# Nested TensorE loop, and the narrow tile of a pairwise-product network as 64x64 products

### Which function is being tuned?

```python
def _L0_rec_ref(inputs, W0, W1):      # inputs (512, 32, 32), W0 (1024, 128), W1 (4096, 128)
    b, n, k = inputs.shape
    x = inputs
    res = []
    for W in (W0, W1):
        prev = x.shape[1]
        z = jnp.einsum('bhd,bmd->bhmd', inputs, x).reshape(b, n * prev, k)
        x = jnp.einsum('bpd,pj->bjd', z, W)
        res.append(x)
    return jnp.sum(jnp.concatenate(res, axis=1), axis=-1)      # (512, 256)
```

### What does the change do?

TensorE's program becomes two nested loops: an outer one over the two halves, whose first inner turn makes the staged products in the first half and, in the second, the natural products and the first output, cut into four parts. The narrow tile, until now 8 matmuls of 128 rows, 48 outputs and 128 columns, becomes 16 of 64 rows, 48 outputs and 64 columns, in two PSUM banks. The room for that comes from the accumulator, which shares a bank with t2. ScalarE squares the corner cells; GpSimd copies x into xe, ahead of its xb loads.

```diff
+        t1_ps = [... nc.psum_tensor(f"t1_ps{k}", [P, 2, 512], F32) ... for k in range(2)]
         t2_ps = [... nc.psum_tensor(f"t2_ps{k}", [P, 512], F32) ... for k in range(2)]
-        te_ps = ctx.enter_context(nc.psum_tensor("te_ps", [P, 512], F32))
-        acc_ps = ctx.enter_context(nc.psum_tensor("acc_ps", [P, 512], F32))
+        te_ps = ctx.enter_context(nc.psum_tensor("te_ps", [P, 2, 512], F32))
+        acc_ps = t2_ps[1]
         cube_ps = [acc_ps, t2_ps[0]]
...
         @block.gpsimd
-            for o in range(OCTS):
-                ...
-                    pool.wait_ge(te_done, o - RING + 1)
-                ... four xb loads
+            def copy_x(o):
+                if o % PART_OCTS == 0:
+                    pool.wait_ge(x_loaded[o // PART_OCTS], 16)
+                pool.tensor_copy(xe[o % 2][:, :, 0:FIELDS], x[:, o * OCT:(o + 1) * OCT, :]).then_inc(xe_copied, 1)
+
+            for o in range(RING):
+                pool.wait_ge(xb_cleared, o + 1)
+                load_xb(o)
+            copy_x(0)
+            copy_x(1)
+            for o in range(OCTS - 2):
+                pool.wait_ge(te_done, o + 1)
+                if o + 2 not in LATER:
+                    copy_x(o + 2)
+                if o + RING < OCTS:
+                    load_xb(o + RING)
+                if o + 1 == CHUNK_OCTS:
+                    for later in LATER:
+                        copy_x(later)
...
         @block.vector, products(o)
                 if o >= 2:
-                    dve.wait_ge(t1_done, 2 * (o - 1))
-                    dve.wait_ge(t2_done, o - 1)
+                    dve.wait_ge(t1_done, o - 1)
                 ... z1
+                if o >= 2:
+                    dve.wait_ge(t2_done, o - 1)
                 ... z2
-                corners = ...
-                if o >= 2:
-                    dve.wait_ge(te_done, o - 1)
-                dve.tensor_tensor(xe[r][:, :, FIELDS:X_COLS]..., corners, corners, ALU.mult).then_inc(ze_made, 1)
...
         @block.scalar
-            def copy_x(o):
+            def square_corners(o):
                 ...
-                act.activation(xe[o % 2][:, :, 0:FIELDS], x[:, o * OCT:(o + 1) * OCT, :], ACT.Copy).then_inc(xe_copied, 1)
+                act.activation(xe[o % 2][:, :, FIELDS:X_COLS]..., corners, ACT.Square).then_inc(ze_made, 1)
...
         @block.tensor, second_tile
+                if r == 1:
+                    pe.wait_ge(acc_copied, more // 2 + ACC_CREDIT)
...
         narrow_tile
                 for i in range(QUAD):
-                    for side in range(2):
-                        g = side * QUAD + i
-                        batches = te_ps[side * 64:side * 64 + X_COLS, :].rearrange("p (q i n) -> p q i n", q=2, i=QUAD)
-                        last = pe.matmul(batches[:, :, i, :], xe[r][:, g, :],
-                                         xb[rb][:, :, g, :], start=True, stop=True, tile_position=(0, side * 64))
+                    for row in range(2):
+                        rows = slice(row * 64, row * 64 + 64)
+                        for side in range(2):
+                            g = side * QUAD + i
+                            last = pe.matmul(te_ps[side * 64:side * 64 + X_COLS, row, i * 64:(i + 1) * 64], xe[r][rows, g, :],
+                                             xb[rb][rows, 2 * row:2 * row + 2, g, :],
+                                             start=True, stop=True, tile_position=(row * 64, side * 64))
...
+            def between_part(part):
+                if part == 0:
+                    natural_products()
+                elif part == 1:
+                    first_sums(0, range(0, 20))
+                elif part == 2:
+                    first_sums(0, range(20, FIELDS))
+                    second_sums(0, range(0, 8))
+                else:
+                    second_sums(0, range(8, HALF))
+                    last_sums(0)
...
-            with pe.Fori(0, 1 + CHUNK_OCTS // RING) as turn:
-                for k in range(RING):
-                    with pe.If(turn < 1):
-                        staged_part(k)
-                    with pe.Else():
-                        cubes(k, turn // 2)
-            natural_products()
-            output(0)
-            for o in range(CHUNK_OCTS, OCTS):
-                cubes(o, 0)
-            output(1)
+            with pe.Fori(0, CHUNKS) as chunk:
+                with pe.Fori(0, 1 + CHUNK_OCTS // RING) as turn:
+                    for k in range(RING):
+                        with pe.If(turn < 1):
+                            with pe.If(chunk < 1):
+                                staged_part(k)
+                            with pe.Else():
+                                between_part(k)
+                        with pe.Else():
+                            cubes(k, chunk * (CHUNK_OCTS // RING) + turn // 2)
+            first_sums(1, range(FIELDS))
+            second_sums(1, range(HALF))
+            last_sums(1)
```

More of the change, by code:

```diff
@@ L45, with k42_kernel @@
 PARTS = (0, 6, 12, 18, STAGED)
-def k30_kernel(nc, x_dims, w0_turned, w0_rows, w1, out):
+def k42_kernel(nc, x_dims, w0_turned, w0_rows, w1, out):
     with ExitStack() as ctx:
@@ L89, in k30_kernel @@
         out_sb = sb("out_sb", [P, 2, CHUNK_B])
-        t1_ps = [ctx.enter_context(nc.psum_tensor(f"t1_ps{k}", [P, 512], F32)) for k in range(4)]
+        t1_ps = [ctx.enter_context(nc.psum_tensor(f"t1_ps{k}", [P, 2, 512], F32)) for k in range(2)]
         t2_ps = [ctx.enter_context(nc.psum_tensor(f"t2_ps{k}", [P, 512], F32)) for k in range(2)]
-        te_ps = ctx.enter_context(nc.psum_tensor("te_ps", [P, 512], F32))
-        acc_ps = ctx.enter_context(nc.psum_tensor("acc_ps", [P, 512], F32))
+        te_ps = ctx.enter_context(nc.psum_tensor("te_ps", [P, 2, 512], F32))
+        t1_banks = [t1_ps[k][:, row, :] for k in range(2) for row in range(2)]
+        te_banks = [te_ps[:, row, :] for row in range(2)]
+        acc_ps = t2_ps[1]
         cube_ps = [acc_ps, t2_ps[0]]
-        staged_ps = [te_ps] + t1_ps + t2_ps
-        natural_ps = [t1_ps[0], t1_ps[1], t2_ps[0], t1_ps[2], t1_ps[3], t2_ps[1], te_ps]
+        staged_ps = te_banks + t1_banks + [t2_ps[0][:, :], t2_ps[1][:, :]]
+        NATURAL_T1, NATURAL_T2, NATURAL_TE = (0, 1, 3, 4), 2, (5, 6)
+        natural_ps = [t1_banks[0], t1_banks[1], t2_ps[0][:, :], t1_banks[2], t1_banks[3]] + te_banks
         d_row1 = nc.dram_tensor("d_row1", (P, FIELDS, J), F32, kind="Internal").ap()
@@ L160, in k30_kernel @@
         NEAR_STORES, EXTRA_STORES, GRAM_LOADS = 8, 4, 8
-        T1_BANKS, T2_BANKS, TE_BANKS = 4, 2, 1
+        T1_CREDIT, T2_CREDIT, TE_CREDIT, ACC_CREDIT = 2, 2, 1, 1
         LATER = (CHUNK_OCTS, CHUNK_OCTS + 1)
@@ L269, in store_te @@
             def store_te(c):
-                sp.wait_ge(te_free, TE_BANKS + CHUNK_OCTS * (c + 1))
+                sp.wait_ge(te_free, TE_CREDIT + CHUNK_OCTS * (c + 1))
                 for side in range(2):
@@ L301, in store_out @@
                 sp.dma_start(out[J:2 * J, cols], out_sb[:, 0, :]).then_inc(out_stored, 16)
-                sp.wait_ge(acc_copied, c + 1)
+                sp.wait_ge(acc_copied, ACC_CREDIT + c + 1)
                 sp.dma_start(out[0:J, cols], out_sb[:, 1, :]).then_inc(out_stored, 16)
@@ L342, in _, with load_xb @@
                 pool.memset(xb[r][:, :, :, :], 0.0).then_inc(xb_cleared, 1)
-            for o in range(OCTS):
+            def load_xb(o):
                 r = o % RING
                 cols = slice(o * OCT * FIELDS, (o + 1) * OCT * FIELDS)
-                if o < RING:
-                    pool.wait_ge(xb_cleared, o + 1)
-                else:
-                    pool.wait_ge(te_done, o - RING + 1)
                 for b in range(GROUP_B):
@@ L434, in products @@
                                   half[:, :, :, 8:16].unsqueeze(3).broadcast_to(shape), ALU.mult).then_inc(z2_made, 1)
-                corners = xs.rearrange("p (g n i) -> p g i n", g=OCT, i=4)[:, :, 0:4:3, :]
-                if o >= 2:
-                    dve.wait_ge(te_done, o - 1)
-                dve.tensor_tensor(xe[r][:, :, FIELDS:X_COLS].rearrange("p g (c n) -> p g c n", c=2),
-                                  corners, corners, ALU.mult).then_inc(ze_made, 1)
             def add_extra():
@@ L460, in add_natural @@
                 dve.wait_ge(natural_done, n + 1)
-                dve.tensor_tensor(v_piece(n, False), natural_ps[n % len(natural_ps)][:, :], v_piece(n, False), ALU.add)\
+                dve.tensor_tensor(v_piece(n, False), natural_ps[n % len(natural_ps)], v_piece(n, False), ALU.add)\
                     .then_inc(natural_added, 1)
@@ L500, in copy_staged @@
                     target = across_flip_stage[:, i - ACROSS - PIECES // 2, :]
-                act.activation(target, staged_ps[i % len(staged_ps)][:, :], ACT.Copy).then_inc(staged_copied, 1)
-            def copy_x(o):
+                act.activation(target, staged_ps[i % len(staged_ps)], ACT.Copy).then_inc(staged_copied, 1)
+            def square_corners(o):
```

(128 more changed lines are left out.)

### What does the profiler show before the change?

One profiled execution on the slowest core, in us unless ns is written; L12 is line 12 of the kernel. 1 busy time (PEld: TensorE's weight loads), 2 busy tenths in 40 slices (PEclk: granted clock), 3 DMA queues, 4 the chain that ended last, 5 costly groups with the idle time before them and its releaser, 6 DMA issues.

```text
span 143.8 us, 4855 instructions
## 1 busy us (share of the span) xinstructions
PE 137.9 (96%) x2128; PEld 105.7 (73%) x2128; DVE 65.3 (45%) x126; ACT 58.8 (41%) x111; POOL 36.4 (25%) x77
## 2 busy tenths in 40 slices
PE   6999999999979999999999999998999999999992
PEld 5642444399969994328888888988888888888881
DVE  0754900039987806996997000486889000000000
ACT  3076678668858871000100000686777640000011
POOL 8997000006664655000000000164530000000000
PEclk9999999999999999999999999999999999999999
DMA  4999997967999997699981730031110048607102
GB/s 130 344 369 338 292 248 199 293 212 237 380 283 282 308 386 243 230 326 378 435 244 32 219 109 0 5 113 44 41 41 5 5 82 200 141 31 265 53 0 73
DMA packets 18577, 27.39 MB, mean 190 GB/s; under 512 B 2112, under 2 KB 12096, under 8 KB 18112
## 3 DMA queue, kind: packets, MB, share of 16 engines
q1 hardware_dynamic: 16512, 25.04, 55.5%
q0 software_dynamic: 2048, 2.10, 5.4%
HBM read 16.65 MB, written 10.49 MB: 189 GB/s over the span
## 4 chain that ended last, share of the span: by engine, by line
PE 95%; issue 1%; DVE 1%; POOL 0%; ACT 0%; DVEq 0%; POOLq 0%
PE t_ps L677 12%; PE t_ps L690 11%; PE acc_ps L718 10%; PE t_ps L718 10%; PE te_ps L707 9%; PE t_ps L722 5%; PE acc_ps L722 5%; PE t_ps L647 4%; PE t_ps L624 4%; PE t_ps L631 4%; PE t_ps L609 4%; PE acc_ps L602 3%; PE acc_ps L733 3%; PE t_ps L652 2%; PE t_ps L692 2%; PE t_ps L616 1%
## 5 line engine op out<-in xcount | busy, mean ns | idle before, releaser
L352 POOL DMA_DIRECT2D xb<-x_dims x64 | 31.9, 505 | 68.6 <-PE te_ps L707 68.4
L517 ACT ACTIVATE t<-t_ps 128x512 f32<-128x512 f32 x32 | 17.4, 596 | 24.2 <-PE t_ps L677 24.2
L419 DVE TENSOR_TENSOR z<-x 128x384 f32<-128x384 f32 x16 | 8.9, 559 | 35.4 <-PE t_ps L692 31.8
L677 PEld LDWEIGHTS t_ps<-xb,z 64*64 64x64 f32 x1024 | 16.7, 134 | 5.6 <-issue 4.8
L677 PE MATMUL t_ps<-xb,z 64*64 64x64 f32 x1024 | 19.0, 221 | 1.7 <-DVE z L427 1.0
L432 DVE TENSOR_TENSOR z<-x 128x1024 f32<-128x1024 f32 x16 | 19.5, 1220 | 0.0
L690 PE MATMUL t_ps<-xb,z 128*64 128x64 f32 x256 | 18.7, 225 | 0.2 <-issue 0.2
L692 PE MATMUL t_ps<-xb,z 128*64 128x64 f32 x256 | 18.8, 225 | 0.0
L707 PE MATMUL te_ps<-xb,xe 128*48 128x128 f32 x256 | 17.1, 273 | 0.2
L690 PEld LDWEIGHTS t_ps<-xb,z 128*64 128x64 f32 x256 | 16.3, 137 | 1.4 <-issue 0.3
L692 PEld LDWEIGHTS t_ps<-xb,z 128*64 128x64 f32 x256 | 16.3, 137 | 0.1
(11 more groups left out here) (69 smaller groups left out, 153.4 us busy)
## 6 DMA issues: line engine op xcount, KB each, us to landing
d_te<-te SPq DMA_DIRECT2D x4, 768.0 KB, 10.3
w_sb<-w SPq DMA_DIRECT2D x8, 256.0 KB, 5.0
x<-x_dims SPq DMA_DIRECT2D x4, 512.0 KB, 8.4
xb<-x_dims POOLq DMA_DIRECT2D x64, 32.0 KB, 4.8
v<-d_row SPq DMA_DIRECT2D x1, 2048.0 KB, 8.9
d_row<-te SPq DMA_DIRECT2D x4, 256.0 KB, 3.4
d_flip<-te SPq DMA_DIRECT2D x4, 256.0 KB, 3.5
d_row<-flip SPq DMA_DIRECT2D x2, 512.0 KB, 12.6
```

What stands on the lines that cost most here:

```text
L352: pool.dma_start(xb[r][rows, b, :, :].rearrange("p g f -> p (g f)"), x_dims[rows, cols])\
L517: act.activation(target, t1_ps[bank % 4][:, :].rearrange("p (c b h) -> p c h b", c=2, h=FIELDS), ACT.Copy).then_inc(t1_free, 1)
L677: last = pe.matmul(t1_ps[(2 * o + row) % T1_BANKS][pairs, g * 64:(g + 1) * 64], z1[r][rows, g, pairs], batches, start=True, stop=True, til ...
```

### How fast was the old version?

| what | value |
|---|---|
| median of 3 runs | 145.81 us (144.81 to 146.32) |
| the profiled execution's own time | 145.63 us |
| its span in the trace | 143.8 us |
| TensorE matmul / weight load busy | 137.9 us (96%) / 105.7 us (73%) |
| VectorE, ScalarE, GpSimd busy | 65.3 us (45%), 58.8 us (41%), 36.4 us (25%) |
| granted TensorE clock in each of the 40 slices | 9 tenths or more |
| chain of waits: TensorE's share | 95% |
| VectorE's four products of a tile and its corner product, mean | 559, 286, 686, 1220 and 393 ns |
| ScalarE: a 512-column copy out of PSUM / its copy of x, mean | 596 to 598 ns / 408 ns |
| GpSimd: issue of one xb load, mean; issue to landing, median | 505 ns; 4.8 us |

### What was expected?

TensorE was taken to bound the kernel in both cube stages. Gains of 6.3 us in twelve later tiles and 0.5 us added for short waits and branches gave 145.8 - 6.3 + 0.5 = 140.0 us, range 136.8 to 144.5.

### Faster or slower?

Slower: a run takes 3.4% more time than it did.

The changed kernel takes 150.9 us (median of 10 runs, 149.66 to 151.6) against 145.84 us before: a ratio of 1.0336, 95% interval 1.029 to 1.0381. It is slower. The profiled execution spans 149.6 us, 5.8 us more than before.

The account below looks back on a forecast made before the run.

Parts of the forecast that it names:

- short waits and branches: Whole kernel: a flat 0.5 us added to the forecast time for short waits and branches.
- The way named as the strongest for a slower kernel: Every tile: longer jumped-over code makes TensorE wait, 16 times 0.75 us less 5.2 us, about 152.6 us; chance of slower 0.12.
- The narrow tile: Each batch tile: 32 records of 64 columns take 0.55 us instead of 0.87, 0.33 us less, 5.2 us over sixteen.
- the 21.9 us of the prediction: Second half's eight tiles: from 26.93 to about 21.9 us, through the shorter narrow tile and the loop.
- The loop over the second half: Second half's eight tiles: as part of the loop instead of straight-line code they should cost 2.4 us less.
- The first four tiles: First half: they keep little, their 1.3 us turning into waiting, since the xb reload the fifth tile awaits hardly moves.
- GpSimd and the swap: Small operations: ScalarE's square fits into 2.72 us, VectorE waits less, GpSimd's copy and four issues near 2.7 us with slack.

### Why was the prediction wrong?

**The main cause.** The kernel became slower because TensorE waited 5.0 us for its own code in the staged products, in a branch that lasted 5.53 us, and then ran at the lower clock for some 4 us, which cost 2.3 us more. The wait is for code: a 16 KB packet of instruction DMA moved within that branch, from 19.29 to 20.21 us, and the branch ended 1.4 us behind it; before the branch the sequencer had stood still for another, at a place without a branch (13.70 to 14.76). The changed code that lengthened this wait does not even run there. Putting 105 matmuls that are never executed into the old kernel's loop, and nothing else of the change but four more branches, took it from 146.26 to 152.55 us, with the same gap (4.6 us) and the same fall of the clock. The Trainium skill ("Runtime: NRT & Kernel Launch", "Instruction fetch mechanics") has the kind of wait, a fetch forced by a taken branch; the trace agrees, and adds the sizes, 2 to 5.5 us in this stage.

**The step that failed** is the term of 0.5 us for "short waits and branches". It stood in the sum without a row, and in the old trace TensorE shows no idle time at its branches. But the old kernel had branches of 2.6 and 3.8 us, hidden behind queued matmuls of 0.86 us. A wait that does not show on the engine was taken for a wait that does not exist. In the changed kernel TensorE's waits put down to nothing but issue came to 9.8 us (5.0 in the staged products, 3.9 ahead of fourteen tiles, 0.9 ahead of the natural products), and the low clock to 2.3 us. These 12.1 us, where the sum had 0.5, are more than the whole miss of 10.9 us.

**The way named as the strongest for a slower kernel**, code jumped over making TensorE wait, was right in kind and wrong in place and size. It was put at every tile with 0.75 us, for 152.6 us in all; measured were one wait of 5.0 us where no tile runs yet, and only about 0.2 us at most tiles, which is no wait for code, since no 16 KB packet of instruction DMA moved between 36.19 and 137.46 us. That its 152.6 us lies near the measured 150.9 us is luck.

**The narrow tile** was said to give 0.33 us each. It became 0.28 us shorter (0.59 for 0.87), and then gave nothing, since tiles still begin 3.05 us apart: about 0.21 us of waiting appeared behind it, and the next first tile lost its overlap (1.16 us for 1.09). The sequencer has a branch (0.21 us), a register operation (0.16 us) and two waits between two tiles, 0.73 us from the branch to the next matmul (41.75 to 42.48). The wide matmuls hid that in their 0.87 us; 0.59 us is too short for it. The Trainium skill's "Advanced Engine Details and Errata", section "Control Flow Timing", gives about 108 ns for a compare-and-branch; the median here is 213 ns, and the measurement decides. With the narrow tile wide again in the same loops, tiles began 3.05 us apart without a wait, and the whole kernel took 144.53 us, 6.4 us less than as changed. With one branch for four tiles instead of one for each, the second half's tiles began 2.61 us apart and took 22.2 us, close to the 21.9 us of the prediction: the gain is there, and larger than forecast, when nothing stands ahead of the next tile and the code is in place. That kernel lost far more in its first half, where it waited for code (171.92 us in all).

**The loop over the second half** was rightly priced at 2.4 us: with the wide narrow tile that half took 24.46 us instead of 26.93. It was right that straight-line code waits there; undone alone, with the 64x64 tile kept, that half took 29.77 us.

**The first four tiles.** The reading was that the fifth tile waited for the reload of xb, and that this wait would stay. For the old kernel the trace bears it out: the last piece of that reload landed at 41.36, TensorE's wait for it ended at 41.39, and the tile's own z1 was done at 38.49. But the wait did not stay. The changed kernel waits 0.67 us there with the reload landed at 48.18, before the sequencer came to that wait (48.6), and as long again at the same place of the second half (109.40), where it had landed at 104.85; so this is the end of a turn of the loop, two branches in a row. The four tiles took 12.63 us instead of 13.15.

**GpSimd and the swap** were called harmless, and were: GpSimd's copy took 0.92 us on average, more than twice ScalarE's 0.41, and with all three operations back on their engines the kernel took 150.49 us.

**Open.** Why a layout needs which packet at which moment was not found. Joining the four branches of a turn into one, with the same work, made 171.92 us of 150.9, with eleven 16 KB packets of instruction DMA during the first half's tiles instead of none. And 73 matmuls that never run left the time at 146.15 us, though TensorE ran dry for 1.9 us. The step from there to 105 is not smooth: with 73 the two packets were waited for together, in one branch, and with 105 one after the other. What in the code puts them there, and why the second packet began to move only 3.2 us behind the begin of the changed kernel's branch (16.1 and 19.29), is not shown.

### What carries over to other kernels?

Look at the sequencer's branch records, not only at the engine's idle time: a branch of several microseconds may hide behind queued work, and any change that lengthens the code in a loop, run or not, can bring it out. The times of the instruction packets tell a wait for code from a wait for the sequencer's own work. Shortening matmuls in front of a branch also shortens what hides that branch, so a gain per tile has to be checked as the distance between tiles, and not as the duration of the part. Price a change of loop structure by running the structure alone: here the loops without the new tile were a little faster than the kernel before (144.53 for 145.57 us beside it), and with it slower.

### What was not expected of the hardware?

- Never executed code cost 6.3 us (146.26 to 152.55 us).
- The wait for code was paid twice: 5.0 us idle, then a granted clock of 0.51 (1.2 GHz) for about 4 us. With 2.2 us idle, in the kernel with the wide narrow tile, the clock stayed at 1.00.
- Fewer branches in the loop did not mean less code to bring in: with one branch for a turn instead of four, eleven 16 KB instruction packets moved during the first half's tiles, where none had, and the kernel took 21 us more.
- In straight-line code one 16 KB instruction packet moved for each 64x64 tile, with a wait of 0.4 to 1.4 us in seven of eight. In the changed kernel's loop four such tiles, by the same count an estimated 64 KB, ran all their turns from 36.2 us on without such a packet.
- While GpSimd made its first two copies of x (13.6 to 14.8 us), VectorE's product of 512 columns next to them took 1.13 us (0.88 in the kernel with the wide narrow tile); in the two kernels where GpSimd makes no copies the same product took 0.68 and 0.69. Later copies stood beside the product of 1024 columns and left it at 1.22 us.
